# Zero rows under the operands of score and bias matmuls in a decoder of twelve sublayers

### What is the reference?

```python
# L0 attention: 16 heads of 16, causal
scores = jnp.einsum('bhqd,bhkd->bhqk', q, k) / math.sqrt(Hd)
scores = scores + causal[None, None]
attn = jax.nn.softmax(scores, axis=-1)
out = jnp.einsum('bhqk,bhkd->bhqd', attn, v)
return jnp.einsum('bsd,ed->bse', out, w_out) + b_out
...
# L2 attention: 16 heads of 16, linear, in chunks
s = jnp.einsum('bhncd,bhnmd->bhncm', qc, kc)
s = jnp.where(mask, s, 0.0)
intra = jnp.einsum('bhncm,bhnmd->bhncd', s, vc)
...
# L3 cross attention: 32 query heads of 8, 8 key heads
score = jnp.einsum('bhqd,bhkd->bhqk', qh, kh) / math.sqrt(HEAD_DIM)
attn = jax.nn.softmax(score, axis=-1)
out = jnp.einsum('bhqk,bhkd->bhqd', attn, vh)
return out @ Wfc.T + bfc
...
# L3 ffn: 8 experts of width 64 and a shared one
down = jnp.einsum('td,ebd->teb', x, wd) + bd[None]
shared = _gelu(x @ ws_d.T + bs_d) @ ws_u.T + bs_u
```

### What does the change do?

- In the first attention the score matmuls take all 128 rows. Queries of all four heads of a group stand in one operand; the other is a tile `k_T` of four times the width, which GpSimd clears once and into which it copies, for each group, each head's band of 32 key rows to a place of its own. VectorE's copy of the keys is dropped, and TensorE waits for GpSimd's copies at each group's start.
- In the linear attention and the last cross attention the score matmuls take 32 rows of each band in place of 16 and 9; the added rows hold zeros already.
- Three bias matmuls (the outputs of the first attention and of the last cross attention, the downward projection of the last feed-forward) take 128 rows: ones against a tile that is cleared and has the bias in row 0. The last feed-forward gets a block for that clearing.

```diff
@@ -446,7 +446,7 @@
 
     def product(pe, out, t):
         if bias is not None:
-            pe.matmul(out, core.ones[0:1, :], bias, start=True, stop=False)
+            pe.matmul(out, core.ones[:, :], bias, start=True, stop=False)
         for i, (a, w) in enumerate(rhs_tiles):
             mm = pe.matmul(out, a[:, t * P:(t + 1) * P], w,
                            start=(i == 0 and bias is None), stop=(i == len(rhs_tiles) - 1))
@@ -531,7 +531,7 @@
         self.bkv = a.take(2, DC)
         self.wkv = a.take(DC, 2, D)
         self.wo = a.take(DC, D)
-        self.bo = a.take(D, rows=1)
+        self.bo = a.take(D)
         self.free_from = a.at
         self.n_loads = 4 + self.R
 
@@ -546,6 +546,7 @@
     def zero_pads(self, pool):
         pool.memset(self.wq, 0.0)
         pool.memset(self.bq, 0.0)
+        pool.memset(self.bo, 0.0)
 
     def load(self, core, sp):
         sem, dram = core.loaded[self.arena].sem, core.dram
@@ -559,7 +560,7 @@
                      dram["L0_attn_b_qkv"][D:].rearrange("(d p) -> p d", p=P),
                      allow_slow_non_contiguous=True).then_inc(sem, 16)
         sp.dma_start(self.wo, dram["L0_attn_w_out"].rearrange("(c p) n -> p c n", p=P)).then_inc(sem, 16)
-        sp.dma_start(self.bo, dram["L0_attn_b_out"].rearrange("(a n) -> a n", a=1)).then_inc(sem, 16)
+        sp.dma_start(self.bo[0:1, :], dram["L0_attn_b_out"].rearrange("(a n) -> a n", a=1)).then_inc(sem, 16)
         self.group_load(core, sp, 0)
         core.loaded[self.arena].base += 16 * self.n_loads
 
@@ -772,7 +773,7 @@
         keys_T = Space(core.arenas[self.arena], WEIGHT_F, self.free_from).take(self.GROUPS, T)
         v_T = Space(core.work, WORK_F, WORK_F - DC * T).take(DC, T)
         self.keys_and_values(core, attn, keys_T, v_T, load_next)
-        q_T, k_T = work.take(T), work.take(T)
+        q_T, k_T = work.take(T), work.take(self.R, T)
         v = work.take(NT, D)
         attended = work.take(NT, D)
         attended_T = work.take(DC, T)
@@ -794,6 +795,7 @@
         for s in (*ready, *copied):
             s.base += V_ITEMS + per_body * self.GROUPS
         vb, vc = [x + V_ITEMS for x in rb], [x + V_ITEMS for x in cb]
+        keys_clear, keys_placed = (core.new_signal(f"l0_keys_{x}").sem for x in ("clear", "placed"))
 
         with nc.Block("l0_attention") as block:
             @block.sync
@@ -802,6 +804,18 @@
 
                     sp.wait_ge(core.group_used.sem, used_base + i)
                     self.group_load(core, sp, i)
+
+            @block.gpsimd
+            def _(pool):
+                pool.memset(k_T, 0.0).then_inc(keys_clear, 1)
+                pool.wait_ge(keys_clear, 1)
+                with pool.Fori(0, self.GROUPS) as i:
+
+                    pool.wait_ge(attn.scores_ready, units + i * self.UNITS)
+                    for r in range(self.R):
+                        rows = slice(32 * r, 32 * r + 32)
+                        last = pool.tensor_copy(k_T[rows, r:r + 1, :], keys_T[rows, bass.ds(i, 1), :])
+                    last.then_inc(keys_placed, 1)
 
             @block.tensor
             def _(pe):
@@ -833,9 +847,9 @@
 
                     def operands(u):
                         r, b = u // B, u % B
-                        rows = slice(32 * r, 32 * r + self.HD)
-                        return [(q_T[rows, b * S:(b + 1) * S], k_T[rows, b * S:(b + 1) * S])]
-
+                        return [(q_T[:, b * S:(b + 1) * S], k_T[:, r, b * S:(b + 1) * S])]
+
+                    pe.wait_ge(keys_placed, i + 1)
                     for s in range(self.UNITS + self.VALUES_LAG):
                         if s < self.UNITS:
 
@@ -879,9 +893,6 @@
                                     bank[1][:, :]).then_inc(copied[1].sem, 1)
                 with dve.Fori(0, self.GROUPS) as i:
                     base = units + i * self.UNITS
-
-                    dve.tensor_copy(k_T.rearrange("p (a t) -> p a t", a=1), keys_T[:, bass.ds(i, 1), :])
-
 
                     dve.wait_ge(ready[1].sem, vb[1] + i * per_body + 1)
                     dve.tensor_scalar(q_T[:, HALF:2 * HALF], bank[1][:, :], self.bq[:, bass.ds(i, 1)], None,
@@ -2072,7 +2084,7 @@
                     get(dst[:, r, :, :], wq[:, c, i, r, :, :])
                 get(dst[:, self.R, :, :], wk[:, c, i, :, :])
         get(self.wo, dram["L3_xattn_Wfc"].rearrange("(c p) n -> p c n", p=P))
-        get(self.bo, dram["L3_xattn_bfc"].rearrange("(a n) -> a n", a=1))
+        get(self.bo[0:1, :], dram["L3_xattn_bfc"].rearrange("(a n) -> a n", a=1))
 
     def step_at(self, h):
 
@@ -2159,7 +2171,7 @@
                     for qt in range(QT):
                         for n in range(2):
                             g = 2 * pair + n
-                            rows = slice(32 * g, 32 * g + self.ROWS)
+                            rows = slice(32 * g, 32 * g + 32)
                             mm = pe.matmul(bank[2 * slot + n][:, qt * S:(qt + 1) * S],
                                            queries[rows, i, r, b * S + qt * P:b * S + (qt + 1) * P],
                                            keys[rows, i, b * S:(b + 1) * S], start=True, stop=True)
@@ -2896,7 +2908,7 @@
                         pe.wait_ge(s_masked, m - self.RING + 1)
                     for kt in range(QT):
                         for h in range(2):
-                            rows = slice(32 * (first_head + h), 32 * (first_head + h) + self.HD)
+                            rows = slice(32 * (first_head + h), 32 * (first_head + h) + 32)
                             q, k = (qk_T[rows, i, n, b * S:(b + 1) * S] for n in range(2))
                             out = bank[2 * (m % self.RING) + h]
                             mm = pe.matmul(out[:, 0:S] if kt == 0 else out[:, S:S + P], k[:, kt * P:(kt + 1) * P],
@@ -3466,10 +3478,10 @@
     E, BOT, TOP = 8, 64, 2
     W = E * BOT
     LAST = BOT + E + 1
-    PADDED = False
+    PADDED = True
 
     def zero_pads(self, pool):
-        pass
+        pool.memset(self.b_down, 0.0)
 
     def __init__(self, core, arena):
         a = Space(core.arenas[arena], WEIGHT_F)
@@ -3477,7 +3489,7 @@
         self.gate = a.take(DC, self.E)
         self.w_down = a.take(DC, self.W)
         self.ws_down = a.take(DC, self.BOT)
-        self.b_down = a.take(self.W + self.BOT, rows=1)
+        self.b_down = a.take(self.W + self.BOT)
         self.w_up = a.take(self.W // P, D)
         self.w_last = a.take(D, rows=self.LAST)
 
@@ -3486,8 +3498,8 @@
         for dst, src in ((self.gate, dram["L3_ffn_gate_w"].rearrange("(c p) n -> p c n", p=P)),
                          (self.w_down, dram["L3_ffn_wd"].rearrange("(c p) n -> p c n", p=P)),
                          (self.ws_down, dram["L3_ffn_ws_d"].rearrange("(c p) n -> p c n", p=P)),
-                         (self.b_down[:, 0:self.W], dram["L3_ffn_bd"].rearrange("(a e) n -> a (e n)", a=1)),
-                         (self.b_down[:, self.W:], dram["L3_ffn_bs_d"].rearrange("(a n) -> a n", a=1)),
+                         (self.b_down[0:1, 0:self.W], dram["L3_ffn_bd"].rearrange("(a e) n -> a (e n)", a=1)),
+                         (self.b_down[0:1, self.W:], dram["L3_ffn_bs_d"].rearrange("(a n) -> a n", a=1)),
                          (self.w_up, dram["L3_ffn_wu"].rearrange("(c p) n -> p c n", p=P)),
                          (self.w_last[0:self.BOT, :], dram["L3_ffn_ws_u"]),
                          (self.w_last[self.BOT:self.BOT + self.E, :], dram["L3_ffn_bu"]),
@@ -3544,7 +3556,7 @@
                     for out, w, span in ((bank[t % 2][:, :], self.w_down, slice(0, self.W)),
                                          (bank[2 + t % 2][:, 0:self.BOT], self.ws_down,
                                           slice(self.W, self.W + self.BOT))):
-                        pe.matmul(out, core.ones[0:1, :], self.b_down[:, span], start=True, stop=False)
+                        pe.matmul(out, core.ones[:, :], self.b_down[:, span], start=True, stop=False)
                         for c in range(DC):
                             mm = pe.matmul(out, core.x_T[:, c, t * P:(t + 1) * P], w[:, c, :], start=False,
                                            stop=(c == DC - 1))
```

### Where does the old version spend its time?

The page is one execution under the profiler, slowest core; times in us unless marked ns, Lnnn a source line. Parts: engine busy times, 40 slices in busy tenths (PEclk is TensorE's granted clock), DMA queues, the critical chain, the costliest instruction groups (busy, mean ns, idle before and its releaser), DMA issues. The chain is left out here.

```text
span 3023.0 us, 33038 instructions
## 1 busy us (share of the span) xinstructions
PE 2394.2 (79%) x10689; PEld 1464.0 (48%) x10692; DVE 1312.3 (43%) x3615; ACT 862.3 (29%) x1893; POOL 241.3 (8%) x363
## 2 busy tenths in 40 slices
PE   2897888802498997878628879999989996899987
PEld 0333555501266774444414535655756664544444
DVE  2003666498655624555453544554222223244421
ACT  0001333231433412434433125454112223123311
POOL 0000000041100001111101000000011111100000
PEclk9998555555599998898868678898989998866568
DMA  3211000011000001000001010000011100000000
GB/s 109 51 52 22 2 1 1 1 37 40 18 11 21 0 1 51 14 17 11 16 13 42 1 32 11 10 10 0 0 38 32 31 16 9 17 1 1 1 1 14
DMA packets 99441, 57.13 MB, mean 19 GB/s; under 512 B 64826, under 2 KB 94345, under 8 KB 99018
## 3 DMA queue, kind: packets, MB, share of 16 engines
q1 hardware_dynamic: 83954, 51.71, 6.2%
q10 hardware_dynamic: 15384, 4.13, 0.7%
HBM read 51.95 MB, written 2.82 MB: 18 GB/s over the span
## 5 line engine op out<-in xcount | busy, mean ns | idle before, releaser
L226 PE MATMUL banks<-work 128*128 128x256 f32 (+3 forms) x1040 | 332.5, 457 | 75.6 <-POOL work L2574 37.7
L226 PEld LDWEIGHTS banks<-work 128*128 128x128 f32 (+2 forms) x1040 | 210.6, 238 | 134.0 <-issue 80.8
L304 PE MATMUL banks<-probs_T,work 128*128 128x256 f32 (+1 forms) x768 | 201.3, 388 | 11.3 <-DVE work L340 11.2
L285 PE MATMUL banks<-ident,probs 128*128 128x128 f32 x972 | 184.6, 318 | 19.6 <-DVE probs L597 13.3
L3149 PE MATMUL banks<-weights_even,x_T 128*128 128x384 f32 x512 | 177.2, 491 | 10.0 <-PEq L3065 10.0
L427 POOL TENSOR_SCALAR norm_rstd<-norm_moments 128x1 f32<-128x1 f32 x96 | 24.4, 254 | 1998.8 <-DVE norm_moments L416 1998.5
L285 PEld LDWEIGHTS banks<-ident,probs 128*128 128x128 f32 x972 | 140.6, 172 | 66.9 <-DVE probs L273 21.8
L256 ACT ACTIVATE probs<-masked_scores,neg_max 128x256 f32<-128x256 f32 (+1 forms) x264 | 131.4, 498 | 145.8 <-DVE neg_max L243 145.2
L294 ACT ACTIVATE probs_T<-banks 128x512 f32<-128x512 f32 (+1 forms) x260 | 144.2, 555 | 59.0 <-PE banks L285 58.9
L436 ACT ACTIVATE x_T<-banks 128x256 f32<-128x256 f32 x96 | 36.8, 384 | 411.0 <-PE banks L393 409.6
L304 PEld LDWEIGHTS banks<-probs_T,work 128*128 128x128 f32 (+1 forms) x768 | 120.1, 173 | 64.6 <-issue 35.4
(11 more groups left out here) (422 smaller groups left out, 4052.0 us busy)
## 6 DMA issues: line engine op xcount, KB each, us to landing
work<-input_pieces SPq DMA_DIRECT2D x144, 48.0 KB
weights_even<-in_L_ffn_w_gate SPq DMA_DIRECT2D x16, 192.0 KB, 2.6
weights_even<-in_L_ffn_w_up SPq DMA_DIRECT2D x16, 192.0 KB, 3.4
weights_even<-in_L_ffn_w_down SPq DMA_DIRECT2D x8, 384.0 KB, 4.5
weights_even<-in_L_ffn_w SPq DMA_DIRECT2D x2, 1024.0 KB
weights_odd<-in_L_attn_Wo SPq DMA_DIRECT2D x1, 2048.0 KB
weights_odd<-in_L_attn_Wq SPq DMA_DIRECT2D x8, 256.0 KB
weights_even<-in_L_xattn_W_o SPq DMA_DIRECT2D x8, 256.0 KB, 2.7
```

The costliest lines, as they stand in the source:

```text
L226: mm = pe.matmul(out[:, qt, 0:n], q[:, qt * P:(qt + 1) * P], k[:, 0:n], start=(i == 0), stop=(i == len(parts) - 1))
L285: mm = pe.transpose(self.turn_bank[u % 2][:, at:at + P], self.probs[:, u % self.PROBS, qt, kt * P:(kt + 1) * P], self.ident[:, :])
L304: mm = pe.matmul(self.value_bank[u % 2][rows, 0:S], w, self.probs_T[:, u % 3, kt * S:(kt + 1) * S], start=(kt == 0), stop=(kt == QT - 1))
```

### How fast was the old version?

| what | value |
| --- | --- |
| time, median of 3 (lowest to highest) | 3036.0 us (3017.9 to 3040.5) |
| the profiled execution: its time, its span | 3024.8 us, 3023.0 us |
| TensorE busy, share of the span | 2394.2 us, 79% |
| VectorE busy | 1312.3 us, 43% |
| ScalarE busy | 862.3 us, 29% |
| GpSimd busy | 241.3 us, 8% |
| mean granted clock of TensorE | 0.807 |

### What was predicted before the run?

TensorE and VectorE were taken to alternate in the first attention, TensorE alone to bound the last cross attention; -40 - 30 - 5 - 3 + 8 = -70 us of 3036 gave 2966 us, range 2885 to 3042.

### Faster or slower?

The edit saved 4.3% of the run time.

The change made the kernel faster: 2902.8 us (2893.6 to 2903.4) against 3030.2 us (3017.9 to 3040.5), medians of four executions each (the 3036.0 us of the table above is the median of three of them), a ratio of 0.957 with a 95% interval of 0.953 to 0.962. The profiled execution has a span of 2901.3 us, 121.7 us less than before, and a mean granted clock of 0.846 in place of 0.807.

The account below looks back on a forecast made before the run.

Parts of the forecast that it names:

- first attention: First attention: fuller rows raise the granted clock from 0.54 to about 0.8; some 40 of VectorE's 69 us waiting go.
- GpSimd's copies: First attention: clearing and band copies show ahead of the first group, 8 us with one more barrier; between groups they should hide.
- linear attention: Linear attention, 78.6 us at clock 0.66: score matmuls on fuller rows gain 5 us.
- last cross attention: Last cross attention: 32-row scores of two row groups raise the clock from 0.61 to 0.75, cutting 41 us, 30 counted.
- fuller rows raise the granted clock: All three attention stages: zero rows pay only by raising TensorE's clock between 1.2 and 2.4 GHz, assumed to happen in part.
- a dropped copy: First attention: VectorE loses a copy of 0.69 us per group, a gain of 3 us.

### Why was the prediction wrong?

The direction held, the mechanism (fuller rows raise the granted clock) held in two of the three places that it named and failed in the third, and the gain was almost twice what was forecast: 127 us against 70. In the first attention the prediction counted 35 us in all (40 for the clock and 3 for a dropped copy, less 8 for GpSimd's work), and 1 came. In the last cross attention it counted 30, and 72 came; in the linear attention 5, and 17 came; for the bias matmuls it counted nothing, and 34 came. So one stage was put 34 us too high and the others 88 us too low. That the total was not further off is luck: the errors cancelled in part.

**Main cause.** Most of the gain is TensorE's granted clock, raised by zero rows under the operands. The largest part is the last cross attention: its 9-row score matmuls had left it at 0.65 over 283 us; on 32 rows of the same two bands, with as many columns, it ran at 0.96 in 211 us. A run with nothing but the 32-row slices there and in the linear attention gave 87 us (2943.6 us), and one with nothing but the 128-row bias matmuls 40 us (2990.7 us). Score matmuls of 512 columns at the same clock took 614 ns on 9 rows and 613 ns on 32, so the score matmuls did not get shorter in any other way.

**The last cross attention: mis-sized.** The prediction let the clock rise from 0.61 to 0.75, as two bands of four are not a full array, and counted 30 us; the stage gave 72, and in its score loop the clock was 1.00: two bands of 32 rows were enough. The linear attention was put at 5 us and gave 17, from 0.74 to 0.94 over the stage. Both had TensorE busy for nearly all of the stretch (222 of 230 us in the cross attention), so shorter matmuls became time at once. A forecast between the levels hides that at any time the clock stands at one or the other: in the kernel before, a few us of this stage ran at 1.00 and the next few at 0.50. Nor did rows between give a clock between: 16 in place of 9 gave 277 us at 0.68, in one execution.

**The first attention: the step that failed.** The prediction put the largest term, 40 us, on this stage's clock rising from 0.54 to 0.8. It stayed at 0.55, and the stage gave 1 us, no more than its start varies between runs. The 128 rows do count there: with each transpose made twice the clock came to 0.77 with 128-row scores and stayed at 0.52 with 16-row ones, in one execution each. But fuller rows alone did not raise it. Why they were enough in the two other stages and not here stays open. Nor would the raised clock have given 40 us: a unit (a head of a batch element) takes 3.70 us as changed and 3.29 us at the higher clock, where VectorE is busy 30.1 of 33 us and has become the bound. That is an estimate of 64 x 0.41 = 26 us if the clock were free. A group of heads agrees: with the transposes made as plain matmuls the first of the four groups ran at 0.97 and took 48.8 us from its first scores to its last, against 54.4 in the changed kernel, which is 22 us for four. The runs that raised the clock by added work, by plain matmuls in place of the transposes or by doubling them, took 2900.5 and 2906.7 us, within 4 us of the changed kernel.

**GpSimd's copies: the wrong wait.** The prediction put 8 us ahead of the first group and let the copies between groups hide behind the last scores. Clearing and copies ahead of the first group had that size, 3.5 and 4.3 us, but they were done at 272.6 us, and the scores, which wait for the queries too, began at 273.7 (before the change at 275.3, in all traces between 272.3 and 275.7): nothing showed. Between groups the copies did overlap, but VectorE, which drains the pipeline then, was slower beside them. GpSimd and VectorE in the timeline of the changed kernel, around the end of the first group:

```profile
328.99 4.69 POOL L817 COPY work<-weights_even 32x1024 f32 x4 [56.35 <-PE banks L226]
...
330.40 1.08 DVE L149 TENSOR_SCALAR work<-work 128x384 f32<-128x384 f32 x1
...
331.51 1.27 DVE L151 TENSOR_TENSOR work<-work 128x384 f32<-128x384 f32 x1
```

The same two operations in the kernel before:

```profile
330.16 0.36 DVE L149 TENSOR_SCALAR work<-work 128x384 f32<-128x384 f32 x1
...
330.55 0.56 DVE L151 TENSOR_TENSOR work<-work 128x384 f32<-128x384 f32 x1
```

0.36 became 1.08 us and 0.56 became 1.27 while GpSimd copied. From the start of the last score matmul of a group to the first of the next it was 18.0 to 18.4 us before and 21.0 to 21.7 after, at three hand-overs. Of this 2.4 us each time lie ahead of the matmuls that make the next queries (14.0 us in place of 11.6), where the slower VectorE is; the other 0.3 to 1.3 us lie between the start of these matmuls and the next scores, and there two runs that left this stage as it was took as long. Against that, the scores of a group, from first to last, went from 56.6 to 54.3 us: on 128 rows the score matmuls that follow the 128-row transposes start sooner (at 326 us 0.67 us behind the start of the transposes in place of 0.82) and take 1.49 us a unit in place of 1.65. The two cancel. The 3 us for VectorE's dropped copy were not there to gain: between the first two groups that copy had ended 1.2 us before the queries for which VectorE then waited. The Trainium skill, in "SBUF — State Buffer", section "Who interferes with whom", says that GpSimd and VectorE take turns on a shared pair of ports for a whole instruction, for tensor_scalar in a two-port mode and, where GpSimd reads SBUF, for VectorE's instructions with two inputs from SBUF; the two stretched operations, a tensor_scalar and a tensor_tensor with both inputs in SBUF, agree.

**The bias matmuls: left out of the sum.** The prediction gave them no term. With them alone on 128 rows, the projections behind the first attention and the last cross attention went from 36 us each to 21 and 23, the clock from 0.50 to 0.96 and 0.86, and the last feed-forward from 56 to 51 us. In all four traces with full biases both projections took 20.5 to 23.2 us; in the four with one-row biases no projection took less than 26.8. Part of it is form, not clock. TensorE in the timeline of the kernel before, first projection, at the lower clock:

```profile
577.62 1.22 PE L449 MATMUL banks<-weights_even,ones 1*128 1x256 f32 x2
578.77 2.08 PE L451 MATMUL banks<-weights_even,work 128*128 128x256 f32 x4
580.77 1.22 PE L449 MATMUL banks<-weights_even,ones 1*128 1x256 f32 x2
```

and of the changed kernel, whose first tile is still at the lower clock:

```profile
573.04 1.19 PE L449 MATMUL banks<-weights_even,ones 128*128 128x256 f32 x2 [0.78 <-PEq L489]
574.02 1.91 PE L451 MATMUL banks<-weights_even,work 128*128 128x256 f32 x4
575.73 1.06 PE L449 MATMUL banks<-weights_even,ones 128*128 128x256 f32 x2
```

A tile took 580.77 - 577.62 = 3.15 us with the one-row bias and 575.73 - 573.04 = 2.69 us with the full one, at the same clock (0.50). Both the bias pair and the four matmuls behind it were longer, so the one-row bias cost 0.46 us a tile. At the higher level, in the run with nothing but the 32-row scores, a tile with a one-row bias took 1.69 us, and in the changed kernel one with a full bias 1.30. At 0.46 us, eight tiles are an estimated 3.7 us of the 14 that the first projection gained. The rest is the clock.

### What carries over to other kernels?

Where TensorE is the bound and its granted clock is low although it is busy all the time, look at how many rows its matmuls take: rows of zeros under the operands cost no time at the same clock, and here they brought the higher level in two stages of three. Look at the small matmuls between full ones too: with a bias of one row two whole projections ran at 0.50, with a full one at 0.86 and more. Before counting on a clock, read which engine would bound the stage at the higher one, and keep GpSimd's copies away from a stretch in which VectorE is the one that is waited for.

### What was not expected of the hardware?

- A stage with TensorE busy 272.6 of 284 us ran at 0.65; with less busy time, 193.0 of 212 us, and more rows it ran at 0.96. Busy time as the profile counts it does not order the two.
- Sixteen rows in place of nine left the clock at 0.68 against 0.65, 32 gave 0.96. Numbers between were not tried.
- Doubling the transposes of the first attention raised its clock from 0.55 to 0.77 with 128-row scores, and cost the stage nothing that can be told from one execution; with 16-row scores it left it at 0.52 and cost 28 us.
